# The bias b2 of the down projection: from a matmul per row tile to an addition on VectorE

**Profiler page.** One profiled execution on the slowest core, in us unless ns is written; L12 is line 12 of the kernel. 1 busy time (PEld: TensorE's weight loads), 2 busy tenths in 40 slices (PEclk: granted clock), 3 DMA queues, 4 the chain that ended last, 5 costly groups with the idle time before them and its releaser, 6 DMA issues.

```text
span 193.0 us, 4137 instructions
## 1 busy us (share of the span) xinstructions
PE 184.2 (95%) x1444; PEld 179.4 (93%) x1444; DVE 156.4 (81%) x389; ACT 105.1 (54%) x245; POOL 109.2 (57%) x119
## 2 busy tenths in 40 slices
PE   7899995999999999999999999999999999999990
PEld 7687995999999999999999999999999999999990
DVE  1759799917999489987999499977999699987653
ACT  3567725376236935379236945379236953652930
POOL 1296999667456627477456638367456548580211
PEclk9999998899999999999999999999999999999999
DMA  6994030000300004000400004000300040001011
GB/s 159 328 422 141 0 94 20 0 5 0 109 3 0 0 25 145 0 3 0 144 22 0 2 8 160 0 3 0 109 3 0 2 110 2 0 0 59 0 54 54
DMA packets 7129, 10.56 MB, mean 55 GB/s; under 512 B 707, under 2 KB 5062, under 8 KB 6854
## 3 DMA queue, kind: packets, MB, share of 16 engines
q1 hardware_dynamic: 7110, 10.31, 16.5%
HBM read 8.21 MB, written 2.10 MB: 53 GB/s over the span
## 4 chain that ended last, share of the span: by engine, by line
PE 84%; DVE 6%; issue 3%; DMA 3%; POOL 1%; SPq 1%; ACT 1%; POOLq 0%; DVEq 0%; ACTq 0%
PE bank L305 15%; PE bank L504 8%; PE bank L444 8%; PE bank L445 8%; PE bank L448 8%; PE bank L495 8%; PE bank L385 8%; PE bank L309 7%; PE bank L496 7%; DMA ssm<-ssmT_in 3%; PE bank L436 2%; PE bank L403 2%; PE bank L365 1%; PE bank L374 1%; PE bank L506 1%
## 5 line engine op out<-in xcount | busy, mean ns | idle before, releaser
L648 ACT ACTIVATE h_f<-bank,cols 128x256 f32<-128x256 f32 x64 | 30.6, 488 | 31.4 <-PE bank L448 31.4
L1045 POOL TENSOR_TENSOR h_lo<-h_f,h_hi 128x512 fp32r<-128x512 f32 x28 | 36.3, 1298 | 16.5 <-ACT h_hi L650 15.6
L444 PE MATMUL bank<-x1T_hi,w_hi 128*128 128x256 f32 x128 | 33.9, 289 | 0.0
L445 PE MATMUL bank<-x1T_hi,w_lo 128*128 128x256 f32 x128 | 33.2, 283 | 0.0
L495 PE MATMUL bank<-w_hi,h_hi 128*128 128x256 f32 x128 | 32.2, 289 | 0.0
L1052 POOL TENSOR_TENSOR rstd<-var_eps,mhalf 128x2 f32<-128x2 f32 x15 | 10.8, 723 | 37.3 <-DVE var_eps L847 37.3
L496 PE MATMUL bank<-w_lo,h_hi 128*128 128x256 f32 x128 | 31.4, 281 | 0.0
L650 ACT ACTIVATE h_hi<-bank,cols 128x256 fp32r<-128x256 f32 x56 | 27.6, 493 | 0.0
L765 DVE SCALAR_TENSOR_TENSOR acc<-bank,cols,acc 128x255 f32<-128x255 f32 (+1 forms) x64 | 26.6, 473 | 0.1
L444 PEld LDWEIGHTS bank<-x1T_hi,w_hi 128*128 128x128 f32 x128 | 24.6, 192 | 0.0
L445 PEld LDWEIGHTS bank<-x1T_hi,w_lo 128*128 128x128 f32 x128 | 24.5, 191 | 0.0
(11 more groups left out here) (114 smaller groups left out, 463.8 us busy)
## 6 DMA issues: line engine op xcount, KB each, us to landing
x_f<-u_in SPq DMA_DIRECT2D x8, 256.0 KB, 2.9
w_f<-w_in SPq DMA_DIRECT2D x2, 1024.0 KB, 7.5
u_f<-uT_in SPq DMA_DIRECT2D x7, 256.0 KB, 3.0
out<-r SPq DMA_DIRECT2D x7, 256.0 KB, 3.1
wqkv_f<-wqkvT_in SPq DMA_DIRECT2D x3, 256.0 KB, 4.8
tables<-tables_in SPq DMA_DIRECT2D x1, 320.0 KB, 5.1
ssm<-ssmT_in SPq DMA_DIRECT2D x1, 256.0 KB
h_f<-uT_in SPq DMA_DIRECT2D x1, 256.0 KB, 5.4
```

Of the source, the lines that this page charges most:

```text
L444: pe.matmul(hid(s, g)[:, j, :], w1_hi[:, fs[k]], x1T_hi[:, k, :], start=k == 0, stop=False)
L445: pe.matmul(hid(s, g)[:, j, :], w1_lo[:, fs[k]], x1T_hi[:, k, :], start=False, stop=False)
L648: last = act.activation(h_f[:, g, j, :], hid(s, g)[:, j, :], ACT.Gelu_apprx_tanh, bias=bias)
L1045: pool.tensor_tensor(h_lo[:, 2 * g:2 * g + 2, :], h_f[:, g, :, :], h_hi[:, 2 * g:2 * g + 2, :], ALU.subtract).then_inc(h_lo_done, 1)
```

**Old kernel.**

| | before |
|---|---|
| median of 3 runs | 193.5 us |
| the profiled execution's own time | 195.06 us |
| its span | 193.0 us |
| granted clock, mean | 0.99 |
| TensorE matmul busy | 184.2 us (95%), 1444 instructions |
| VectorE busy | 156.4 us (81%), 389 instructions |
| ScalarE busy | 105.1 us (54%), 245 instructions |
| GpSimd busy | 109.2 us (57%), 119 instructions |
| TensorE in the chain that ended last | 84% |

**Reference program.**

```python
x = layernorm(x + attention(x))            # convolution gate and long filter; these rows are x1
scores = x @ router_weight + router_bias
weights = sigmoid(scores)                  # of every row, since K is 256
h = gelu(x @ w1 + b1, tanh form)
processed = h @ w2 + b2
x = layernorm(x + x + processed * weights)  # the residual, and the FFN's own x plus its addend
```

**Modification.** The matmul with b2 is left out, and the last h_lo product closes the bank. b2 is loaded once as 128 equal rows. VectorE adds gate times b2 to the rows x1 in place, once they have been transposed and the gate is known; the residual waits for that. On ScalarE the tanh stands after the second pair of gelu instead of behind the whole sequence's work (in the last two sequences behind the fourth pair). On VectorE the router's two products stand ahead of the convolution of k instead of behind it, write into two scratch tiles and no longer wait for each other, and the gate is made ahead of the additions. The splits of b2, the matrix sel and its fills are gone.

```diff
@@ sync
-            sp.wait_ge(zeroed, 1)
-            sp.dma_start(b2_f[0:1, :], b2).then_inc(ld_b2, 16)
-            sp.dma_start(b2_f[32:33, :], b2).then_inc(ld_b2, 16)
             sp.dma_start(w2_f[:, :], w2).then_inc(ld_w2, 16)
             load_u(2)
             sp.dma_start(rw[:, :], rw_in).then_inc(ld_rw, 16)
+            sp.dma_start(b2_rows[:, :], b2.partition_broadcast(P)).then_inc(ld_b2, 16)
@@ tensor, ffn_down_lo
-                    pe.matmul(FFN[t][:, 0, :], h_lo[:, f, ts], w2_hi[:, f * D:(f + 1) * D], start=False, stop=False)
-
-                pe.matmul(FFN[t][:, 0, :], sel[:, :], b2_hi[:, :], start=False, stop=True).then_inc(ffn_ready, 1)
+                    last = pe.matmul(FFN[t][:, 0, :], h_lo[:, f, ts], w2_hi[:, f * D:(f + 1) * D], start=False, stop=f == NF - 1)
+                last.then_inc(ffn_ready, 1)
@@ scalar, body
                 gelu(i, 1, both=mid)
+                if front:
+                    gate_tanh(i)
...
                 gelu(i, 3)
+                if not front:
+                    gate_tanh(i)
...
-                gate_tanh(i)
                 if not first:
                     norm2(i - 1)
@@ scalar, prologue
-            split_weight(ld_b2, b2_hi[:, :], b2_f[:, :], b2_hi_done, loads=2)
-            act.wait_ge(ones_set, 2)
-            act.activation(sel[:, :], sel_f[:, :], ACT.Copy).then_inc(sel_set, 1)
@@ vector, route
-                    dve.wait_ge(score_ready, 2 * (s + 1) + t)
-                    dve.scalar_tensor_tensor(out=junk[:, :], in0=x1[s % 2][:, t, :], scalar=1.0, in1=rw[:, :], op0=ALU.mult,
+                    dve.scalar_tensor_tensor(out=junk[:, t, :], in0=x1[s % 2][:, t, :], scalar=1.0, in1=rw[:, :], op0=ALU.mult,
@@ vector
+            def raise_x1(s):
+
+                dve.wait_ge(gate_ready, s + 2)
+                dve.wait_ge(x1T_ready, s + 1)
+                if s == 0:
+                    dve.wait_ge(ld_b2, 16)
+                for t in range(NT):
+                    dve.scalar_tensor_tensor(out=x1[s % 2][:, t, :], in0=b2_rows[:, :], scalar=gate[:, t:t + 1],
+                                             in1=x1[s % 2][:, t, :], op0=ALU.mult, op1=ALU.add).then_inc(x1_raised, 1)
@@ vector, residual2
                 for t in tiles:
+                    dve.wait_ge(x1_raised, 2 * s + t + 1)
                     dve.wait_ge(ffn_ready, 2 * (s + 1) + t + 1)
@@ vector, body
                 if not first:
                     moments2(i - 1)
+                if front or not mid:
+                    route(i)
                 if front:
                     shifted(i + 2, 0)
                     make_kv(i + 2)
                 if mid and not front:
                     split_y2(i + 1)
-                route(i)
+                    route(i)
                 if front:
                     gate_y(i + 1)
+                    make_gate(i)
+                if front and not first:
+                    raise_x1(i)
+                if front:
                     split_y2(i + 1)
...
                 if mid:
                     residual1(i + 1)
+                if first:
+                    raise_x1(i)
...
-                make_gate(i)
+                if not mid:
+                    make_gate(i)
+                    raise_x1(i)
                 if mid and not front:
                     norm1(i + 1)
+                    make_gate(i)
+                    raise_x1(i)
```

More of the change, by code:

```diff
@@ L75, in program @@
         bo = sb("bo", [P, D])
[L76 to L79, removed]
+        b2_rows = sb("b2_rows", [P, D])
         warm = sb("warm", [P, P])
-        sel = sb("sel", [P, P], f32r)
         ssm = sb("ssm", [P, NT, D])
@@ L111, in program @@
         h_lo = sb("h_lo", [P, NF, L], f32r)
-        junk = sb("junk", [P, D])
+        junk = sb("junk", [P, NT, D])
         score = sb("score", [P, NT])
@@ L141, in program @@
         ld_u, ld_x, stored = sem("ld_u"), sem("ld_x"), [sem("stored_even"), sem("stored_odd")]
-        zeroed, ones_set = sem("zeroed"), sem("ones_set")
+        zeroed = sem("zeroed")
         tab_hi_done, tab_lo_done = sem("tab_hi_done"), sem("tab_lo_done")
@@ L148, in program @@
         w2_hi_done, w2_lo_done = sem("w2_hi_done"), sem("w2_lo_done")
-        b2_hi_done, b2_lo_done, b2_set = sem("b2_hi_done"), sem("b2_lo_done"), sem("b2_set")
-        sel_set, warm_set = sem("sel_set"), sem("warm_set")
+        warm_set = sem("warm_set")
+        x1_raised = sem("x1_raised")
         cols_set = sem("cols_set")
@@ L484, in ffn_down_hi @@
                 pe.wait_ge(w2_lo_done, NG)
-                pe.wait_ge(b2_set, 1)
-                pe.wait_ge(sel_set, 1)
                 pe.wait_ge(r2_ready, 2 * s + t + 1)
@@ L700, in body @@
                     norm1(i + 1)
-            act.wait_ge(zeroed, 3)
+            act.wait_ge(zeroed, 1)
             act.activation(gate_t[:, :], mhalf[:, :], ACT.Gelu_apprx_tanh)
@@ L919, in split_h @@
                                   ALU.subtract).then_inc(h_lo_done, 1)
[L921 to L926, removed]
             def body(i, mid=True, front=True, load=True, first=False):
@@ L981, in _ @@
             dve.memset(warm[:, :], 0.0).then_inc(warm_set, 1)
-            dve.wait_ge(zeroed, 2)
-            dve.memset(sel_f[0:1, :], 1.0).then_inc(ones_set, 1)
-            dve.memset(sel_f[32:33, :], 1.0).then_inc(ones_set, 1)
             set_edges()
@@ L1012, in _ @@
             residual1(0)
-            set_b2()
             filter_products(1, 0)
@@ L1083, in body @@
                     add_bo(i + 2)
-            pool.memset(b2_f[:, :], 0.0).then_inc(zeroed, 1)
-            pool.memset(sel_f[:, :], 0.0).then_inc(zeroed, 1)
             pool.memset(mhalf[:, :], -0.5).then_inc(zeroed, 1)
```

**Estimate beforehand.** TensorE, busy for 95% of the span, was taken as the bound. Removing 16 b2 matmuls at 0.12 us saves 1.9 us, with VectorE's added work fitting its waits: 193.5 minus 1.9 is 191.6 us, between 191.0 and 193.1.

**Outcome.** The edit saved 1.4% of the run time.

| | before | after |
|---|---|---|
| median | 193.84 us (193.31 to 194.27, 4 runs) | 191.26 us (190.73 to 191.44, 4 runs) |
| ratio, 95% interval | | 0.9864 (0.9828 to 0.9900) |
| the profiled execution's own time | 195.06 us | 191.26 us |
| its span | 193.0 us | 189.4 us |
| granted clock, mean | 0.99 | 1.00 |

The change made the kernel 1.4% faster. VectorE has 16 additions more and is still not busy for longer than before, because its router products became shorter (0.487 us on average, before 0.842) and its gate too (0.394 us, before 0.717).

The account below looks back on a forecast made before the run.

Parts of the forecast that it names:

- its sum: Whole kernel: 193.5 us minus 1.9 us for 16 b2 matmuls taken off TensorE gives 191.6 us.
- The matmul's price: TensorE, end of each bank: a b2 product costs 0.12 us, the distance between two starts, with nothing hiding it.
- the first long wait of TensorE: Near the start: TensorE's only long wait, 1.95 us, ends with the first normalised rows, which the change doesn't touch.
- What VectorE was to bear: VectorE, each sequence: two more 128x256 operations, 0.9 to 2.8 us together, fit along with the gate's 0.9 us.
- the router products pushing the convolution: VectorE: convolution's end moves 1.1 to 1.95 us, from 104.1 to between 105.2 and 106.1; TensorE's need near 106.1 narrowly met.
- The 0.60 us: VectorE: upper end of 0.4 to 0.6 us for a 128x256 SBUF operation alone, against 1.38 us beside GpSimd.
- the wait for y_hi: VectorE, each sequence: a 2.42 us wait just where the additions are put, so they fit.
- The other side: Router products and additions beside GpSimd's h_lo, convolution late: 2.5 us lost over five sequences, 194.1 us; slower by over 0.5%: 0.06.
- VectorE's busy share of 81%: VectorE is 81% busy but still waits in each sequence, so the additions and gate fit.
- The last sequence: VectorE, last sequence: the two additions fall in its wait for the first bank.

**Why the prediction was right, and where its sum was short.**

**The main cause.** TensorE is the bound, and 16 matmuls with b2 went from it. In the four full sequences, from the second sequence's transposes to the sixth's, it never waits, so nothing hides them. The kernel measured 193.84 us before and 191.26 us after, 2.6 us less; the prediction said 191.6 us with a range of 191.0 to 193.1. With the matmuls left out and nothing else changed, 194.14 us became 192.62 us. With them left out in the new order, 193.69 us became 191.59 us. In the profiled executions the part from the second sequence's transposes to the end, where 14 of the 16 matmuls lie, took 139.70 us before and 137.77 us after.

**The matmul's price.** The prediction took 0.12 us from two starts, 1.9 us for all. Left out in the old order, the 14 matmuls of that part brought 1.44 us, 0.10 us each; with the whole change it became 1.93 us, 0.14 us each, and what was added came with the new order. In the four full sequences alone, the kernel without the matmuls took 86.01 us where the kernel before took 86.94, which is 0.12 us for each of eight. So the price was right where TensorE is full, and 16 matmuls are worth 1.5 to 2.1 us by the two pairs of times above. The Trainium skill has the distance of two back-to-back matmuls at the full clock as N / 2.4 GHz plus about 2.5 ns (TensorE: Matmul & The Clock Gate, "Wait — 56ns, not 53.3ns?"), from which an estimate of 109 ns follows for 256 columns. Here fp32r matmuls of 256 columns, each with its own weight load, started 0.12 us apart, and the measurement decides.

**The term that was missing: the order.** The prediction gave the new order no gain. Moved alone, with the matmul kept, it has none that is clear of noise (193.69 us beside 194.14 us, 139.69 us from the second sequence on beside 139.70). Together with the missing matmuls it has: a kernel without matmul and without additions took 138.26 us for that part in the old order and 137.88 us in the new. Most of these 0.4 us lie outside the full sequences, which differ by 0.14 us. One place is seen in the traces, near the end, where VectorE made the gate (1.03 us) ahead of y and ScalarE stood waiting for y; after, the gate is long made. ScalarE before, then after:

```profile
167.40 0.63 ACT L616 ACTIVATE y_hi<-y 128x512 fp32r<-128x512 f32 x1 [1.53 <-DVE y L828]
```

```profile
163.47 0.63 ACT L607 ACTIVATE y_hi<-y 128x512 fp32r<-128x512 f32 x1 [0.57 <-DVE y L819]
```

Behind that wait come the last gelu and, on GpSimd, the last h_lo, which the bank's last eight matmuls read. Before, it ends at 172.31 us, while these matmuls are under way; after, at 168.44 us, before they start. GpSimd and TensorE before, then after:

```profile
171.03 1.28 POOL L1045 TENSOR_TENSOR h_lo<-h_f,h_hi 128x512 fp32r<-128x512 f32 x1 [0.18 <-ACT h_hi L650]
171.59 1.28 PE L504 MATMUL bank<-w_hi,h_lo 128*128 128x256 f32 x8
```

```profile
165.70 2.74 POOL L1047 TENSOR_TENSOR h_lo<-h_f,h_hi 128x512 fp32r<-128x512 f32 x2 [1.42 <-ACT h_hi L641]
168.60 1.11 PE L496 MATMUL bank<-w_hi,h_lo 128*128 128x256 f32 x8
```

From the first of the eight to the next matmul it is 1.11 us before and 0.96 us after. The two kernels with only one half of the change fall in line: 1.12 us in the old order without the matmul with b2, 0.95 us in the new order with it. That is 0.15 us from the order. With the matmul kept, other places took it back (0.09 us in the full sequences, 0.06 us in the one behind them), which was not followed further; where the rest of the 0.4 us comes from is open.

**The clock.** The prediction set aside the first long wait of TensorE, since no part of the change touches it. That step missed: in the four profiled kernels that have the split of b2 and sel the wait was 1.95 or 1.96 us, in the four without it 1.72 or 1.73 us. The time did not follow, though: TensorE ended this wait at 31.43 us before and 31.47 us after, and with this work put back, used by nothing, the changed kernel took 191.59 us.

Behind the wait comes the clock, which the prediction did not have. In three profiled executions (before; only the matmuls gone; only the order changed) TensorE ran at 1.2 GHz for 3 to 4 us behind a wait of 1.95 to 1.96 us; in four others it stayed at 2.4 GHz behind 1.72 or 1.73 us. That looked like a cause, but with the split of b2 and sel put back the wait was 1.96 us and the clock full. So the length of this wait alone doesn't decide it. In the two profiled spans the clock makes 1.5 of the 3.6 us: some 16 matmuls started 0.215 us apart instead of 0.12.

The medians hardly share it. Of the 20 runs of the kernel before on one chip, seven had a mean clock of 0.988 to 0.991 and took 194.42 to 195.49 us; the thirteen at 0.996 to 0.998 took 193.31 to 194.24 us, with a median of 193.96 us, 0.2 us under that of all 20. The measured 193.84 us lies among these thirteen. So the 0.7 us by which the measured gain (2.6 us) exceeds the sum (1.9 us) is not the clock in the main. The order's 0.4 us is one part of it; another 0.2 us lies outside the span from first to last instruction (195.06 less 193.0 us before, 191.26 less 189.4 after). The rest, and what sets the clock, is open.

**What VectorE was to bear.** The prediction had the two additions at 0.9 to 2.8 us and the router products pushing the convolution by 1.1 to 1.95 us, met narrowly. Both came out at the low end or under it: 0.88 us for the additions, 0.7 us for the push (two products at 0.42 us, 0.842 us on average before), as neither runs beside a long GpSimd operation at its new place. The 0.60 us that the prediction took for a product alone was measured beside the same GpSimd work as the 1.38 us; alone it is 0.42 us. The convolution still ends 1.35 us ahead of its reader. The statement that the additions fit into the wait for y_hi held as far as the runs can tell: without them the kernel took 191.04 us, 0.9863 of the kernel before on the same chip, and with them it took 0.9864. GPSIMD Engine Reference, "1. Specifications", in the Trainium skill calls GpSimd's SBUF interfaces shared with VectorE, with contention for VectorE instructions with two SBUF inputs. The traces agree: the two additions, each with b2's rows and x1 as inputs in SBUF, took 0.88 us alone and 1.80 us beside GpSimd's add of bo.

**The other side.** The prediction's way to a slower kernel (1.4 us operations beside GpSimd, the convolution late, 194.1 us) didn't come. The real danger lay elsewhere and was larger. With gate and additions left at the end of VectorE's work for a sequence, and the rest of the change as it is, the kernel took 198.52 us, ratio 1.0251: slower than before by more than the matmuls bring. There VectorE runs from y_lo to the next residual without idling. In the changed kernel that stretch and the one from the residual to y_lo sum to 1.6 us less than a sequence (y_lo at 107.69 and the next residual at 116.99, 9.3 us; the way back takes 10.56 us when nothing holds it; a sequence takes 21.47 us). Gate and additions there cost 0.88 and 1.8 us, 1.1 us more than the slack, and a sequence took 22.5 us. That makes 4.4 us over the four full sequences; the two behind them lose another 3.1 us. So VectorE's busy share of 81% said little; its one idle gap of 2.42 us was the right place and the end of its work for a sequence was not.

**The last sequence.** The additions were to fall into VectorE's wait for the first bank. They overran it: they end at 182.26 us, the last h_lo matmul of that bank at about 181.8 us, so its residual came some 0.2 us late. It cost nothing that the traces show: the second bank's residual started 0.14 us after its last matmul ended (183.56 + 1.11 us), and from the last transposes to the end the kernel took 17.81 us with the additions and 17.89 us without them. VectorE, then TensorE:

```profile
181.38 0.88 DVE L874 SCALAR_TENSOR_TENSOR x<-b_rows,gate,x 128x256 f32<-128x256 f32 x2
182.18 0.48 DVE L883 SCALAR_TENSOR_TENSOR r<-bank,gate,x 128x256 f32<-128x256 f32 x1
...
184.81 0.48 DVE L883 SCALAR_TENSOR_TENSOR r<-bank,gate,x 128x256 f32<-128x256 f32 x1
```

```profile
183.56 1.11 PE L496 MATMUL bank<-w_hi,h_lo 128*128 128x256 f32 x8
```

**What to carry to other kernels.**

On a TensorE that never waits, as here in the full sequences, a bias matmul at the end of an accumulation costs the distance between two starts (0.12 us). The addition that takes its place costs nothing where it stands in its engine's idle gap, and it costs time where its stretch has less slack than it needs. Find the stretch by walking the loop from engine to engine and summing it against the period, not by the busy share: the same gate and additions cost nothing measurable in one place and 7 us in the other. And before a difference of two traces is explained, compare the granted clock stretch by stretch: here 1.5 of 3.6 us was clock, while the medians differ by 2.6 us with hardly any of it.

**What the runs showed of the hardware.**

- TensorE fell to 1.2 GHz for 3 to 4 us behind a wait of 1.95 or 1.96 us in three profiled executions and did not behind one of 1.96 us in a fourth. The three are the kernel before, the one with only the matmuls gone and the one with only the order changed. Over the runs made with the experiments, and the four of the changed kernel, a mean clock of 0.991 or less stood in 16 of the 48 runs of these three and in none of the 22 of the other five kernels. What sets it is open.
- A 128x256 scalar_tensor_tensor over two SBUF tensors took 0.42 to 0.48 us with GpSimd idle or in a small operation, and 0.830 us on average with the gate and the additions at the end of the sequence, where most of them ran beside GpSimd's adds.
- Time less span was 1.8 to 1.9 us in the profiled executions of the changed kernel and of five others, and 2.1 us before and with only the matmuls removed (195.06 less 193.0, 193.17 less 191.1). These 0.2 us belong to no instruction of the profile; their cause was not tried.
